# Attention by halves of the queries, with half of the output projection between its steps

### What is the reference?

```python
def reference(x, wq, wk, wv, wo, up_weight, down_weight, up_scale, down_scale, output_scale):
    # x [2, 4096, 2048]; 32 query heads, 8 key/value heads, head size 64
    x = x + _layernorm(attn(_layernorm(x), wq, wk, wv, wo))
    x = x + _layernorm(ffn(_layernorm(x), up_weight, down_weight, ...))
    return x
# attn: q, k, v = x @ wq, x @ wk, x @ wv; q, k rotated;
#       softmax(q k / 8) v per head, then @ wo
# ffn:  relu((x @ sign(up_weight).T) * up_scale) @ sign(down_weight).T * down_scale * output_scale
#       up_weight [8192, 2048], down_weight [2048, 8192]
```

### What does the change do?

wk and wv are loaded as float32 and cast on VectorE and ScalarE, and K of three tiles comes before the first V. The flip (transpose) of a tile of the first quarter of Q moves from right behind its rotation to behind the next tile's K. Attention takes all heads for the first 512 queries, then all heads for the other 512, with three accumulator banks in turn in place of two. All remaining Q goes between the steps of the first half; between those of the second half go the output projection, normalisation and transposes of the first four tiles. Behind attention the other four tiles are left, and the matmuls of the first panel on the first four tiles come before the last transpose. In the last group of the last panel the matmuls go tile by tile, with each tile's normalisation behind them, and its addition of the residual on GpSimd (VectorE for the last tile).

In the diff below, lines are cut at "..."; the helpers that are left out (o_norm, o_turn, load_blk, up, down, fold) hold the same operations as the code that they take over, with the halves in buffers of their own. `until` gives up steps until a running estimate of VectorE's work has passed.

```diff
+        def load_w(src, k):
+            p.wait("sync", stg_use[k])
+            return p.dma("sync", wstg[k][:], src[:, k * 2048:(k + 1) * 2048], "sg%d" % k)
+
+        def cast_w(dst, k, t_l):
+            eng = "vector" if k % 2 == 0 else "scalar"
+            p.wait(eng, t_l)
+            if k % 2 == 0:
+                tok = p.v(lambda e: e.tensor_copy(dst[:, k * 2048:(k + 1) * 2048], wstg[k][:]))
+            else:
+                tok = p.s(lambda e: e.copy(dst[:, k * 2048:(k + 1) * 2048], wstg[k][:]))
+            stg_use[k] = tok
+            return tok
...
+        l_wk = [load_w(wk, k) for k in range(4)]
+        load_x(1)
...
+        def q0_flip(t):
+            kq_free[2 + t % 2], kt_free[0] = flip(kqS[2 + t % 2], qt_dst(0, t), t_rq0[t], ktP, kt_free[0])
+            t_qt[0, t] = kt_free[0]
+
+        front(0)
+        t_wk = [cast_w(wk_sb, k, l_wk[k]) for k in range(4)]
+        turn(0)
+        load_x(2)
+        l_wv = [load_w(wv, k) for k in range(4)]
+        front(1)
+        load_x(3)
         for t in range(8, 12):
             load_cs(t)
-        front(0)
-        front(1)
-        turn(0)
-        for t in range(NT):
+        k_mm(0)
+        turn(1)
+        k_rope(0)
+        front(2)
+        k_mm(1)
+        k_flip(0)
+        turn(2)
+        k_rope(1)
+        k_mm(2)
+        k_flip(1)
+        t_wv = [cast_w(wv_sb, k, l_wv[k]) for k in range(4)]
+        k_rope(2)
+        load_x(4)
+        front(3)
+        turn(3)
+        for t in range(2):
+            v_mm(t)
+            v_ev(t)
+        load_x(5)
+        p.wait("gpsimd", *stg_use)
+        for k in range(4):
+            t_wq0 = p.dma("gpsimd", wq0_sb[:, k * 2048:(k + 1) * 2048], wq[0:128, k * 2048:(k + 1) * 2048], "wql")
+        for t in range(2, NT):
             front(t + 2)
-            turn(t + 1)
-            k_mm(t)
-            if t >= 1:
-                flip(KT, (t - 1) * 128, 4096, 4 * 4096, t_rk[t - 1], (t - 1) % 2, kq, ktP)
+            load_x(t + 4)
+            if t >= 3:
+                turn(t + 1)
+                k_mm(t)
+            if t >= 3:
+                k_flip(t - 1)
+            if 9 <= t < 17:
+                q0_flip(t - 9)
             v_mm(t)
-            k_rope(t)
+            if t >= 3:
+                k_rope(t)
             if t >= 8:
                 load_cs(t + 4)
             v_ev(t)
             if 8 <= t < 16:
-                q_mm(t - 8, 0, 16, wq0_sb, t_wq0)
-                q_rope(t - 8)
-                q_flip(t - 8)
-        flip(KT, (NT - 1) * 128, 4096, 4 * 4096, t_rk[NT - 1], (NT - 1) % 2, kq, ktP)
-        p.wait("gpsimd", t_q[7])
+                q0_mm(t - 8)
+                q0_rope(t - 8)
+        k_flip(NT - 1)
...
+        pv = [ps2.enter_context(nc.psum_tensor(f"pv{i}", [128, 512], F32)) for i in range(3)]
+        fP = ps2.enter_context(nc.psum_tensor("fP", [128, 512], F32))
+        fT = fP.ap().bitcast(BF16)
+
+        steps = [(hf, pi, kc) for hf in range(2) for pi in range(16) for kc in range(32)]
...
+        def q_tile(b, t, buf, w_sb):
+            p.wait("tensor", f_free[0])
+            tk = None
+            for ic in range(16):
+                p.wait("tensor", t_wl[buf][ic // 4])
+                tk = p.mm(fP[:], xnT_own[:, ic * 1024 + t * 128: ic * 1024 + t * 128 + 128],
+                          w_sb[:, ic * 512:(ic + 1) * 512], ic == 0, ic == 15, sig=(ic == 15))
+                yield
+            t_b, t_r = rope(fP, cs_own, t * 96, kqF, kqF_free[0], rpF, tk, t_cso)
+            yield from until(vec_busy(2.1))
+            if t < 4 and b >= 2:
+                yield from until(128 * (b - 1))
+                p.wait("vector", qt_used[0, b - 2])
+            kqF_free[0], f_free[0] = flip(kqF, qt_dst(b, t), t_r, fT, t_b)
+            t_qt[b, t] = f_free[0]
+            yield from until(vec_busy(0.5))
+            return tk
+
+        def q_fill():
+            s1 = [(p.now("t"), p.now("v"), p.now("s"))] * 4
+            load_blk("wa", wqA, wq, 1, s1)
+            load_blk("wb", wqB, wq, 2, s1)
+            yield from until(16)
+            for t in range(0, 4):
+                tk = yield from q_tile(1, t, "wa", wqA)
+            load_blk("wa", wqA, wq, 3, [(tk,)] * 4)
+            for t in (4, 0, 1, 2, 3, 5, 6):
+                yield from q_tile(2, t, "wb", wqB)
+            for t in range(0, 8):
+                tk = yield from q_tile(3, t, "wa", wqA)
+            load_blk("wa", wqA, wq, 1, [(tk,)] * 4)
+            yield from q_tile(2, 7, "wb", wqB)
+            for t in range(4, 8):
+                tk = yield from q_tile(1, t, "wa", wqA)
+            wo_free[0] = [(tk,)] * 4
...
+        def o_acc(t, q, grab):
+
+            b = t % 2
+            for t_ in range(t):
+                yield from o_turn(t_)
+            p.wait("tensor", f_free[0])
+            tk = None
+            for ic in range(16):
+                p.wait("tensor", t_wl["wf"][ic // 4], t_ao[0, ic])
+                tk = p.mm(fP[:], aoT[0][:, ic * 512 + t * 128: ic * 512 + t * 128 + 128],
+                          wo0[:, ic * 512:(ic + 1) * 512], ic == 0, ic == 15, sig=(ic == 15 or (grab and ic % 4 == 3)))
+                if grab and ic % 4 == 3:
+                    wo_free[0][ic // 4] = (tk,)
+                yield
+            while t >= 2 and t_n[t - 2] is None:
+                yield
+            p.wait("vector", tk, yF_free[b], bF_free[b], t_sp[t - 2] if t >= 2 else None)
+            p.v(lambda e: e.tensor_copy(yF[b][:, q * 512:(q + 1) * 512], fP[:]))
+            f_free[0] = p.v(lambda e: e.bn_stats(bst[b][:, q * 6:q * 6 + 6], fP[:]))
+            yield from until(vec_busy(1.45))
...
+        def o_fill():
+            for a in (0, 2):
+                for q in range(4):
+                    load_blk("wf", wo0, wo, q, wo_free[0])
+                    if a == 2 and q == 2:
+                        load_panels(3, "wp3", [qt_used[1, 1]])
+                    if a == 0 and q == 0:
+                        yield from until(now[0] + 14)
+                    wo_free[0] = [None] * 4
+                    for t in (a, a + 1):
+                        yield from o_acc(t, q, t == a + 1)
+                        if q == 3:
+                            behind.append(o_norm(t))
+
+            load_blk("wf", wo0, wo, 0, wo_free[0])
+            load_panels(2, "wp2", [wo_free[0][3][0]])
+            for t in (2, 3):
+                while t_x2T[t] is None:
                     yield
-                q_flip(b * 8 + 7)
-                yield
-
-        units = q_units()
-        t_wo = [None] * 3
-
-        def load_wo(first, last, k):
-            for i in range(first, last):
-                t_wo[k] = p.dma("gpsimd", wo_sb[i][:], wo[i * 128:(i + 1) * 128, :], "wol%d" % k)
-
+                    yield from o_turn(t)
+            load_panels(1, "wp1", [t_n[2], t_n[3], t_sp[2], t_sp[3]])
+
+        def step():
+            next(fill, None)
+            for g in list(behind):
+                if next(g, 1):
+                    behind.remove(g)
...
+        fill = fills()
         s_mm(0)
         s_mm(1)
         s_exp(0)
         for s in range(NS):
-            pi, hf, kc = steps[s]
+            now[0] = s
             s_mm(s + 2)
             if s + 1 < NS:
                 s_exp(s + 1)
             s_pv(s)
-            if kc == 31:
+            if s % 32 == 31:
                 s_norm(s)
-            blk, off = s // 256, s % 256
-            if blk < 3 and off >= 48 and (off - 48) % 3 != 2:
-                next(units, None)
-            if s == 256 * 3 + 2:
-                for _ in units:
-                    pass
-            if s == 256 * 3 + 4:
-                p.wait("gpsimd", wq_done[0], t_pv[s])
-                load_wo(0, 12, 0)
-                load_wo(12, 16, 1)
+            step()
+        while t_x2T[3] is None:
+            now[0] += 1
+            step()
...
+            p.wait("tensor", wo_free2[b])
+            tl = t - 4
+            toks = [None] * 4
+
+            def one(q, ic):
+                p.wait("tensor", *(t_wl["wf"] if q == 0 else [t_wp[q]]))
+                p.wait("tensor", t_ao[1, ic])
+                toks[q] = p.mm(woP[b][:, q * 512:(q + 1) * 512],
+                               aoT[1][:, ic * 512 + tl * 128: ic * 512 + tl * 128 + 128],
+                               wo_q[q][:, ic * 512:(ic + 1) * 512], ic == 0, ic == 15, sig=(ic == 15))
+            if t == 4:
+                for q in (0, 2, 3, 1):
+                    for ic in range(15):
+                        one(q, ic)
+                for q in (0, 2, 3, 1):
+                    one(q, 15)
+            else:
+                for q in range(4):
+                    for ic in range(16):
+                        one(q, ic)
...
+        p.wait("sync", *att)
+        p.wait("scalar", *att)
+        p.wait("vector", *att)
+        stage_w(0, 0, 0)
+        stage_w(0, 1, 1)
+        load_res(4)
+        p.wait("sync", t_ao[1, 15], xn2F_free[0])
+        load_res(5)
+        wo_mm(4)
+        wo_ln(4)
```

(234 more changed lines are left out.)

394 lines of the change are left out of this document (163 added, 231 removed).

### What does the profiler show before the change?

How to read it: one execution, slowest core, us unless ns; L and a number is a source line. 1 busy time by engine, 2 the same in 40 slices (tenths; PEclk the granted TensorE clock), 3 DMA queues, 4 the chain that set the end, 5 groups by cost and what they waited for, 6 DMA issues and landing times.

```text
span 2569.7 us, 29377 instructions; the slowest of 8 cores (2547.8 to 2569.7 us)
## 1 busy us (share of the span) xinstructions
PE 2326.8 (91%) x11136; PEld 888.2 (35%) x11136; DVE 760.1 (30%) x1075; ACT 1495.6 (58%) x1417; POOL 29.0 (1%) x47
## 2 busy tenths in 40 slices
PE   3988999998999989999999897799999999999991
PEld 1544542222222222222222243244444444444440
DVE  2655632231232322222222255111111111111355
ACT  2534669998999989999999533322322322322313
POOL 1000000000000000001000000000000000000000
PEclk8999999999999999999999998799999999999996
DMA  9312430002000100003400032743443443443623
GB/s 192 131 69 86 139 67 1 1 1 33 1 1 1 26 8 1 1 1 53 79 1 1 33 126 104 257 153 131 170 158 131 168 160 132 165 163 131 222 106 131
DMA packets 38615, 226.87 MB, mean 88 GB/s; under 512 B 8656, under 2 KB 8656, under 8 KB 13776
## 3 DMA queue, kind: packets, MB, share of 16 engines
q1 hardware_dynamic: 31392, 203.57, 21.5%
q0 software_dynamic: 5904, 21.01, 5.0%
q10 hardware_dynamic: 1184, 0.43, 0.1%
HBM read 229.21 MB, written 16.78 MB: 96 GB/s over the span
## 4 chain that ended last, share of the span: by engine, by line
PE 84%; DVE 6%; DMA 4%; ACT 3%; issue 3%; POOL 0%; SPq 0%; DVEq 0%; ACTq 0%; POOLq 0%
PE ffnP L62 34%; PE sc L62 13%; PE pvA L62 12%; PE pvB L62 8%; PE vP L62 4%; PE kP L62 4%; PE qP L62 4%; PE woP L62 2%; DMA wv_sb<-wv 2%; DMA wq_sb<-wq 1%; PE tpP L66 1%; ACT ex L442 1%; DVE nsA L461 1%; DVE nsB L462 1%; DMA stg<-upw 1%
## 5 line engine op out<-in xcount | busy, mean ns | idle before, releaser
L442 ACT ACTIVATE ex<-sc,ebias 128x1024 bf16<-128x1024 f32 x1024 | 1038.8, 1161 | 49.4 <-PE sc L62 48.0
L653 ACT ACTIVATE pan<-stg 128x2048 bf16<-128x2048 f32 x128 | 234.6, 1898 | 628.4 <-PE ffnP L62 603.6
L62 PE MATMUL ffnP<-xn2T,pan 128*128 128x512 bf16 x2048 | 448.3, 382 | 18.9 <-ACT pan L653 18.9
L62 PE MATMUL ffnP<-pan,hid 128*128 128x512 bf16 x2048 | 442.7, 379 | 0.0
L62 PE MATMUL sc<-QT,KT 64*128 64x512 bf16 x2048 | 402.2, 386 | 31.7 <-ACT ex L442 1.1
L62 PE MATMUL pvA<-ex,VT 128*128 128x512 bf16 x1024 | 400.5, 391 | 18.9 <-DVE nsA L461 18.5
L62 PE MATMUL pvB<-ex,VT 128*128 128x512 bf16 x1024 | 390.2, 381 | 6.7 <-DVE nsB L462 6.7
L62 PEld LDWEIGHTS ffnP<-xn2T,pan 128*128 128x128 bf16 x2048 | 201.0, 98 | 265.5 <-issue 27.0
L62 PEld LDWEIGHTS ffnP<-pan,hid 128*128 128x128 bf16 x2048 | 200.4, 98 | 241.6
L62 PEld LDWEIGHTS sc<-QT,KT 64*128 64x128 bf16 x2048 | 110.5, 93 | 471.3 <-issue 468.8
L62 PE MATMUL qP<-wq_sb,xnT_own 128*128 128x512 bf16 x512 | 176.6, 383 | 18.8 <-DMA wq_sb<-wq 17.3
(11 more groups left out here) (69 smaller groups left out, 1126.7 us busy)
## 6 DMA issues: line engine op xcount, KB each, us to landing
stg<-upw SPq DMA_DIRECT2D x64, 1024.0 KB, 7.5
stg<-dnw SPq DMA_DIRECT2D x64, 1024.0 KB, 7.3
xb<-x SPq DMA_DIRECT2D x32, 1024.0 KB, 5.8
wq_sb<-wq POOLq DMA_DIRECT2D x16, 512.0 KB, 13.2
wo_sb<-wo POOLq DMA_DIRECT2D x16, 512.0 KB, 27.7
xres<-x SPq DMA_DIRECT2D x8, 1024.0 KB, 4.9
xr2sp<-xres SPq DMA_DIRECT2D x8, 1024.0 KB, 4.4
out<-dacc SPq DMA_DIRECT2D x8, 1024.0 KB, 3.9
```

Source lines behind the costliest of these rows:

```text
L62: return self.do("tensor", lambda e: e.matmul(out, lhsT, rhs, start=start, stop=stop), "t" if sig else None)
L442: t_e[s] = p.s(lambda e: e.activation(ex[s % NE][:], sc[s % 2][:], AF.Exp, bias=ebias[:], scale=0.125))
L653: t_sign[n, k] = p.s(lambda e, k=k, n=n: e.activation(pan[n % 2][:, k * 2048:(k + 1) * 2048], stg[k][:], AF.Sign))
```

### How fast was the old version?

| | us |
|---|---|
| profiled execution, its time | 2571.32 |
| its span on the slowest core (others from 2547.8) | 2569.7 |
| TensorE busy (91%) | 2326.8 |
| ScalarE busy (58%) | 1495.6 |
| VectorE busy (30%) | 760.1 |
| GpSimd busy (1%) | 29.0 |
| TensorE waits for the rotated K or Q before their flips (ktP) | 19.3 |
| TensorE waits for wq from memory | 17.3 |
| TensorE waits for the two attention accumulators (pvA, pvB) | 18.5 and 6.7 |

### Faster or slower?

Change in run time: -5.0%.

The changed kernel took 2442.86 us (median of 4 runs, 2430.39 to 2527.37) against 2568.83: a ratio of 0.9495, with a 95% interval of 0.9408 to 0.9583. Two runs, the profiled one among them, took 2430.4 and 2430.9 us; one took 2454.8, with two cores at a granted clock of 0.978 in place of 0.989, and one was disturbed and is left out of the ratio, so stages are compared in the profiled runs.

What follows compares the result with a forecast made beforehand. TensorE was taken as idle at start and end, pacing projections and feed-forward, with exponentials pacing attention. The sum 2569 - 40 - 10 - 105 + 6 - 38 gave 2382 us; predicted 2385, range 2345 to 2430 us.

Steps and rivals of the forecast that it cites:

- the output projection: Behind attention: 172 us for eight tiles becomes 67 us for four, with last normalisation and first panel load hidden; -105 us.
- the start: Up to the beginning of attention: V earlier, less work left and fewer waits for flips; about -40 us.
- the feed-forward part: Feed-forward matmuls: still matmul-bound, as before, perhaps +6 us for the second panel.
- the end: After the last matmul: 54 us of normalising shrinks to one tile's chain and a backlog, about 16 us; -38 us.
- Attention: Attention stage: 1095 us becomes 1085 us, with waits for wq and accumulators mostly gone; -10 us.
- the argument by two paces: Attention steps: exponentials pace plain steps at 0.995 us, matmuls those with one extra at 1.08 us; 0.085 us over.
- 0.085 us for each of 640: Attention: 384 Q and 256 output projection matmuls each cost the step's excess over the exponential, 54 us together.
- 9 us for V: Start: with plain loads and K of three tiles done meanwhile, V begins at about 43 us instead of 51.7.
- 9 for less work left: Start: when V begins, 9 us less work is left to do.
- most of 19.3 for waits before flips: Start: moving the flip of Q behind the next K removes most of 19.3 us of waits.
- The forecast's rival: Q and projection tiles: the shared bank makes TensorE wait on VectorE, 1.3 us a step, near 2600 us; slower given 0.02.

### Why was the prediction wrong in size?

The direction and the main term were right: faster, and through the output projection. The time lay outside the range of 2345 to 2430 us, since three terms of the sum were too good: the start by 25 us, the feed-forward part by 14 and the end by 13. Attention and the output projection each came out 3 us better than forecast. The span fell by 140.9 us where 187 were forecast.

**The main cause of the gain is the projection taken out from behind attention.** That stage went from 172.1 to 64.5 us, forecast as 67. Four tiles fewer, at 17 us a tile, are 68 of these 107.6 us. The other 40 are the last tile's normalisation and the load of the first panel of weights, which now lie behind other matmuls. In the kernel before, that load stood by itself in the chain of work that ended last:

```profile
1611.80 17.49 DMA stg<-upw
```

The price was paid in attention, and it was small: with 192 of the 256 matmuls left out there, attention fell by 16.7 us, 0.087 each. All 256 cost 17 to 22 us (an estimate, since the 64 that were left stood alone in their steps and may have cost less each), against the 68 (4 x 17) that four more tiles take in a row. What the transposes and the normalisation between the steps cost, no run shows. That all eight tiles behind attention would take the old time again was not tried.

Here the argument by two paces was right: a step without an extra matmul takes about 0.99 us, set by the exponential, one with it 1.08, set by TensorE. But the changed kernel has 16 such steps in a row, and the price depends on that. In the kernel before, Q's matmuls stood in two steps of three (TensorE, cut; each sc line begins a step, the qP lines are the extra matmuls):

```profile
417.92 0.39 PE L62 MATMUL sc<-QT,KT 64*128 64x512 bf16 x2
...
418.69 0.38 PE L62 MATMUL qP<-wq_sb,xnT_own 128*128 128x512 bf16 x1
...
420.62 0.38 PE L62 MATMUL qP<-wq_sb,xnT_own 128*128 128x512 bf16 x1
420.94 0.39 PE L62 MATMUL sc<-QT,KT 64*128 64x512 bf16 x2
```

These three steps, with two extra matmuls, took 3.02 us (417.92 to 420.94), against 2.99 for three at 0.995: under 0.02 us a matmul. The forecast charged 0.085 us for each of 640 without looking at their spacing. Spread over the 1024 steps they would fit in two of three; that was not tried.

Attention became 12.9 us shorter all the same. The waits for wq (17.3 us) went, and those for the accumulators fell from 25.2 to 4.5 us; these 38 us less 17 to 22 are 16 to 21. What remains of the difference no run settles; Q's matmuls, which now stand 16 in a row too, may be part of it.

**The start: -40 forecast, -15 measured, the largest miss.** The working named 9 us for V (43 us instead of 51.7), 9 for less work left and most of 19.3 for waits before flips, 37 us at most. The step that failed was the first V matmul at 43 us, with K of three tiles done by then. V began at 62.8, and that is 20 of the 25 us. The loads were not late: the last part of wv was there at 44.9 us, 2 us after the forecast, with the DMA at 303 to 336 GB/s from 10 to 40 us. The other 18 us are program order. VectorE's casts of wv stood behind the copy of a flipped K, which TensorE made only after K of the third tile (45.76 to 49.8 us), so wv was cast at 52.9, 8 us after it landed. Then V stood behind the transposes of the fourth x tile, whose normalisation stood behind the rotation of the third tile's K: another 10 us. With the old casting loads in the new order V began at 65.5, so the plain loads themselves were worth some 3 us at most.

Putting the first two V tiles ahead of those transposes made V begin at 54.6 us, but gained nothing at the end of the stage, because the sixth x tile came late behind the casting loads of wq. With those loads moved behind K of the sixth tile as well, attention began at 338.5 to 343.4 us instead of 345.8 to 348.9, and the kernel took 2424.3 us. Taking away the first cause alone moved nothing, taking away both did; the loads of wq alone were not tried. The forecast had attention begin at 324 us, so most of the miss stayed even then.

The flips are the rest of that miss: the forecast had most of 19.3 us of waits go, and 9.9 stayed. The flip of Q now comes right after the flip of K, into the same bank, and waits each time 1.2 us for the copy out of it (8 times).

**Feed-forward: +6 forecast, +20 measured.** The forecast gave 6 us for the second panel's load, for which no wait came up, and put everything else at nothing. But VectorE works in order, and the evictions of the first panel's hidden values stood behind the last tile's statistics (TensorE waited 5.5 us) and behind the multiplication of a down scale whose load had just been issued (6.5 us). After each wait 32 matmuls took 10.0 and 9.1 us instead of 7.07. The transposes of the last tile, now inside this stage, take 1.1 us and a wait of 1.3. Together that is 19 of the 19.6 us. With the scale's use moved behind the second panel its wait and its slow matmuls went, and the kernel took 2423.3 us. The wait behind the statistics was only read from the trace; no run took it away. The Trainium skill says in "PSUM — Partial Sum Buffer", section "Engine vs sequencer instructions", that VectorE's queue is strict FIFO; the trace agrees: VectorE stood idle 11.67 us for the one load, with the evictions behind it. In the kernel before it waited 9.20 us for the same load, but while TensorE was waiting for the first panel anyway:

```profile
1616.90 1.29 DVE L640 TENSOR_SCALAR sf_sb<-sf_sb,outs_sb 128x2048 f32<-128x2048 f32 x1 [9.20 <-DMA sf_sb<-dns]
```

**The end: 16 us forecast, 29 measured.** Tile by tile the chain did hide behind the matmuls, but GpSimd needed 2.7 us for an addition of 128x1024 (14 in 37.2 us), two for a tile, where a tile's matmuls last 3.5 us. So it fell behind, and it was still adding 23 us after the last matmul. VectorE's multiplication took up to 2.9 us instead of 0.69 beside it, but VectorE was done 4.5 us sooner. Without GpSimd's additions the tail was 15 us, near the 16 that were forecast for the chain with its backlog. The mis-sized term is the backlog, on GpSimd.

The forecast's rival (one bank for all the extra matmuls, 1.3 us a step) did not come about: a step with an extra matmul took 1.08 us.

### What carries over to other kernels?

Work moved into a stage that another engine paces costs only what it goes over that pace, and less where it is spread over the steps than where it stands in every one; read both paces from rows, and then look for the stage that it left. For an early start, follow each engine's program order from the first wait backwards: a load that came sooner brings nothing while the consumer stands behind another tile's chain, and a repaired order brings nothing while the next tile's load shares the queues with weights that are needed later. An operation that nobody needs yet, with a wait of its own, doesn't belong ahead of evictions on an engine that works in order. When work goes to an idle engine, set its time for a tile against the pace at which tiles come.

### What did the runs show of the hardware?

While GpSimd added, VectorE's multiplication of two operands in SBUF took 1.71 to 2.90 us in four of the last six tiles, against 0.69, and the last tile's addition of 128x1024, with two operands in SBUF too, took 2.58 us on average against 1.22. The addition with one operand in PSUM stayed at 0.69 and the statistics, with one operand, at 0.69. With GpSimd's additions gone all multiplications took 0.69. The Trainium skill, "SBUF — State Buffer", section "SBUF: two separate sides", has a port pair that VectorE and GpSimd share under an exclusive lock, which a VectorE operation with two SBUF inputs needs against a GpSimd operation that reads SBUF. The trace agrees: of VectorE's operations only those with two inputs in SBUF grew, and the four multiplications grew by about the rest of the GpSimd addition that was running (1.0 to 2.2 us). In the other two of the six tiles the multiplication had started 0.02 us ahead of a GpSimd addition; it took 0.69 us, and the additions took 2.90 and 2.89 us instead of 2.34.

A short idle stretch of TensorE cost more than its length. After 5.5 us of waiting the granted clock between 1508.5 and 1520 us was 0.74, between its levels of 1.2 and 2.4 GHz (0.5 and 1.0), and 32 matmuls took 10.0 us instead of 7.07.
